# Spreading the keys with one broadcast product, and other PSUM banks for the first scores

## The chip, the cores and the metric

The kernel runs on the 8 cores of one Trainium2 chip, with no traffic between them. Each of the four sequences of the batch is worked on by two cores; both compute the two token groups up to the last layer norm of the transformer part, and each then does half of the tokens in the mixture of experts. The metric is the device time of the slowest core, in microseconds (us), as the median of several runs.

## The reference

The input is x with 4 sequences of 512 tokens of width 128, all in fp32. Four blocks follow each other, each added to x and normalised:

```
x = ln(x + cumulative_key_pooling(ln(x)))       # block 0
x = ln(x + clip(x @ sign(W) * scale + bias))    # block 1
for l in range(4):                              # block 2, causal linear attention, 16 heads of 8
    q, k, v = x @ Wq, x @ Wk, x @ Wv            # q, k through elu + 1
    att = causal(q k^T) v / (causal(q k^T) 1 + eps)
    x = ln(x + att @ Wo)
    x = ln(x + gelu(x @ W1) @ W2)
x = ln(x + moe(x))                              # 8 experts, the 128 best tokens each
```

The attention can be computed in chunks: within a chunk by masked scores, across chunks by a running state (the sum of k v^T per head).

## The kernel before, in words

The transformer part runs as 8 units, u = 0 to 7: layer u // 2, token group u % 2 (256 tokens each). Unit u does the attention of its own layer and group together with the feed-forward part of unit u - 1, so that the two fill each other's gaps. Every engine has its program written out by hand, in a fixed order; semaphores alone tie the engines together. Nothing is scheduled by a planner.

The attention of a unit has chunks of 32 tokens (NC = 8). With 16 heads of 8 features on 128 partitions, a chunk's scores are made by one 128x128 product: the keys, features on the partitions, are written four times side by side into `keys_g` ([128, 2, NC, 4, C]), copy g multiplied by column g of the 0/1 mask `same_g`, which keeps the heads whose number is g modulo 4; the queries are spread over `queries_j` in the same manner by four copies of 32 partitions (ACT, L761). The first half of the chunks is `scores(u, 0)`, the second `scores(u, 1)` (PE, L433). `spread_keys` (DVE, L1006) writes copies 0 to 2 of the keys as three products with a scalar column, `spread_last_keys` (POOL, L1293) copy 3. `sum_keys` (DVE, L1012) is a running sum of the keys over the tokens, `weigh_key_sums` (POOL, L1311) multiplies it by the queries into `qk_sum`, and `denominators` (PE, L439) sums that over each head. `states` (PE, L420) makes the k v^T products of all chunks, which `prefix_states` (DVE, L1018 to L1027) masks and sums up.

The order of one unit u from 2 to 7:

- PE: keys, values and queries projected (L393, L403, L399), five products that only keep the clock up (`keep_clock`, L329), keys transposed (L318), z1 of unit u - 1 transposed (L480), `states`, `mlp_up` of u - 1 (L491), `scores(u, 0)`, `denominators`, `mlp_down` of u - 1 (L501), `scores(u, 1)`, `attend_before` (L452), `attend_within` (L462), one `keep_clock`, z2 of u - 1 transposed (L510), `output` (L471).
- ACT: exponentials of keys and queries, the keys by token, `x1T` (L750), the four copies of the queries (L761), the GELU table loaded (L814), four GELUs (L766), the other table (L818), the denominators inverted (L772, L776), the statistics' roots, and xT (L786), the input of unit u + 1.
- DVE: residual sum y1 (L1051) and its statistics, values with bias (L999), keys (L985, L987), z1 (L886), queries (L992, L994), `sum_keys`, `spread_keys`, `prefix_states`, eight copies of the values (`spread_last_values`, L285), the first masked scores (L1034), y2 (L1063) and its statistics, the second masked scores, z2 (L886), the division into attT (L1045).
- POOL: `residual1` (L1316, L1320), `spread_last_keys`, `weigh_key_sums`, eight copies of the values (L285), `residual2`.

Unit 0 has no feed-forward part and has the end of block 1 in it. There DVE's order is: queries, residual and statistics of group 1, `sum_keys`, `spread_keys`, z of group 1 (L886), and `scores(0, 0)` also waits for xT of group 1. Unit 1 has its keys and queries made inside unit 0, behind the division (L1045): `spread_keys(1)` stands there, before `queries_map(1)` and y1.

PSUM has 8 banks of 512 fp32 columns. The states' products go to columns 256 to 319 of banks 1 to 4 (`kv_ps`). The scores take banks 3 and 4 whole (`s_ps`), so `scores(u, 0)` must wait until DVE has read the states (`s_kv`). Attention and output projection have the two halves of bank 5 (`o_ps`, `wo_ps`).

Of the kernel before, what the change touches and what calls it, by code (L numbers as in the profile page):

```python
# [14 lines left out]
T = S // G  # L15
# [6 lines left out]
C = 32  # L22
NC = T // C
# [8 lines left out]
UNITS = L * G  # L32
# [6 lines left out]
def build(nc, a, out):  # L39
    f32 = mybir.dt.float32  # L40
    ALU = mybir.AluOpType
# [4 lines left out]
    with ctx:  # L46
# [141 lines left out]
        kv_ps = bank[:, 1:1 + RT, T:T + NT * C]  # L188
        s_ps = [banks[3], banks[4]]
        o_ps, wo_ps = banks[5][:, 0:T], banks[5][:, T:2 * T]  # L190
        h_ps = [banks[6 + f // 2][:, f % 2 * T:(f % 2 + 1) * T] for f in range(NF)]
# [20 lines left out]
        def over_tiles(row):  # L212
# [32 lines left out]
                             "pe_z1T", "pe_h", "pe_y2", "pe_z2T"))  # L245
        s_qe, s_ke, s_qm, s_km, s_q, s_k, s_v, s_vg, s_vd, s_kg, s_kp, s_qj, s_ktm = (
            sem(n) for n in ("s_qe", "s_ke", "s_qm", "s_km", "s_q", "s_k", "s_v", "s_vg", "s_vd", "s_kg",
                             "s_kp", "s_qj", "s_ktm"))
        s_kv, s_kc, s_st, s_ks, s_qk, s_p, s_ld, s_iT, s_att = (
# [65 lines left out]
        def _(pe):  # L315
# [8 lines left out]

            def keep_clock(n, bank=4):


                for _ in range(n):
                    pe.matmul(banks[bank][:, 0:128], ident[:, :], ident[:, :], start=True, stop=True)  # L329
# [81 lines left out]
            def states(u):  # L411

                pe.wait_ge(s_ktm, u + 1)
                pe.wait_ge(s_v, u + 1)
                for t in range(NT):
                    for s in range(4):
# [7 lines left out]
            def scores(u, i):  # L424
                pe.wait_ge(s_kg, 3 * (u + 1))
                pe.wait_ge(s_kp, u + 1)
                pe.wait_ge(s_qj, 4 * (u + 1))
                pe.wait_ge(s_kv, u + 1)
                if u == 0:
                    pe.wait_ge(s_xT, G)  # L430
                for k in range(4):
                    n = 4 * i + k
# [144 lines left out]
            for u in range(UNITS + 1):  # L577
                if u < UNITS:
                    if u != 1:
                        project_keys(u)  # L580
                    project_values(u)
                    if u != 1:
                        project_queries(u)
                        keep_clock(5)
                if u == 0:
# [289 lines left out]
        def _(dve):  # L875
# [126 lines left out]
            def spread_keys(u):  # L1002

                dve.wait_ge(s_k, u + 1)
                for g in range(3):
                    dve.tensor_scalar(keys_g[:, u % 2, :, g, :], kT[:, u % 2].rearrange("p (n c) -> p n c", c=C),  # L1006
                                      same_g[:, g:g + 1], None, ALU.mult).then_inc(s_kg, 1)

# [100 lines left out]
            for u in range(UNITS + 1):  # L1109
# [14 lines left out]
                if u == 0:  # L1124
                    residual0(5)
                if u < UNITS:
                    sum_keys(u)
                    if u != 1:
                        spread_keys(u)
                if u == 0:  # L1130
# [106 lines left out]
        def _(pool):  # L1237
# [52 lines left out]

            def spread_last_keys(u):
                pool.wait_ge(s_k, u + 1)
                pool.tensor_scalar(keys_g[:, u % 2, :, 3, :], kT[:, u % 2].rearrange("p (n c) -> p n c", c=C),  # L1293
                                   same_g[:, 3:4], 1.0, ALU.mult, ALU.mult).then_inc(s_kp, 1)

            def spread_first_values(u):

                pool.wait_ge(s_v, u + 1)
                pool.wait_ge(s_kp, u + 1)
                pool.wait_ge(s_qk, u + 1)  # L1300
# [46 lines left out]
            for u in range(UNITS):  # L1347
                if u == 1:
                    spread_last_keys(u)
                if u:  # L1350
                    residual1(u - 1)
                if u != 1:
                    spread_last_keys(u)
                weigh_key_sums(u)
# [88 lines left out]
```

## Time and profile before

| | us |
|---|---|
| median of 3 runs | 190.96 |
| lowest and highest run | 189.75, 192.53 |
| profiled execution, its own time | 190.28 |
| profiled execution, span of its slowest core (core 4) | 188.5 |
| spans of all eight cores | 185.6 to 188.5 |

Times are of the slowest core. The span runs from the first to the last instruction of a core; the 1.8 us beside it lie around the program. PE is TensorE's matmul stream, PEld its weight loads, which overlap it; DVE is VectorE, ACT ScalarE, POOL GpSimd. Successive instructions of an engine overlap by up to 0.1 us, so durations add up to a little more than the time from start to start.

### The profile page before, as it was taken

To read this page: it belongs to the slowest core of one execution; us is meant where nothing else is said; L and a number is where in the kernel's file an instruction comes from. 1 tells how busy PE (TensorE), PEld (TensorE's weight loads), DVE (VectorE), ACT (ScalarE), POOL (GpSimd) and SP (SyncE) were. 2 spreads that over 40 slices of the span, in tenths; PEclk is the share of its full clock that TensorE was granted. 3 is DMA by queue.
4 is the path that set the end of the run, shared out by engine and by line. 5 is a ranking of instruction groups with operands and counts; after the bars stand their busy time and mean duration, and the time that the engine had idled before them with its cause. 6 is when DMAs were issued, how large, how long until landed. Compare 5 with 4: busy or idle time off the path is not lost.

```text
span 188.5 us, 6118 instructions; the slowest of 8 cores (185.6 to 188.5 us)
## 1 busy us (share of the span) xinstructions
PE 166.9 (89%) x2494; PEld 148.2 (79%) x2494; DVE 146.1 (78%) x458; ACT 107.3 (57%) x234; POOL 74.4 (39%) x169
## 2 busy tenths in 40 slices
PE   6486858699799899899899899899899999999992
PEld 6355538588798798798798798788788899999982
DVE  1388757989677987988988979979987373899954
ACT  3254343424954965956956956956936546552452
POOL 7960001751863813813814823833704334100020
PEclk9957558879999999999999999999999999999999
DMA  3999873995000000000000000000000000000000
GB/s 77 219 252 161 256 241 72 362 311 166 5 3 0 3 3 2 3 3 3 0 3 3 0 7 2 3 5 0 5 3 0 3 0 0 2 3 0 0 3 28
DMA packets 7852, 10.45 MB, mean 55 GB/s; under 512 B 1168, under 2 KB 4624, under 8 KB 7696
## 3 DMA queue, kind: packets, MB, share of 16 engines
q1 hardware_dynamic: 7824, 10.06, 19.9%
q8 instruction: 20, 0.33, 0.7%
q14 instruction: 8, 0.07, 0.1%
HBM read 9.93 MB, written 0.13 MB: 53 GB/s over the span
## 4 chain that ended last, share of the span: by engine, by line
PE 50%; DVE 33%; ACT 7%; issue 3%; DMA 3%; POOL 1%; SPq 1%; DVEq 0%; ACTq 0%
PE bank L433 8%; DVE keys_g L1006 7%; PE bank L501 7%; PE bank L550 6%; PE bank L543 5%; PE bank L452 4%; DMA x_in<-in_x 3%; PE bank L393 3%; PE bank L329 3%; PE bank L462 3%; DVE bn L878 3%; DVE k_sum L1012 2%; DVE z L886 2%; PE bank L403 2%; PE bank L439 2%
## 5 line engine op out<-in xcount | busy, mean ns | idle before, releaser
L329 PE MATMUL bank<-ident 128*128 128x128 f32 x172 | 26.8, 301 | 1.5 <-POOL ident L1244 1.5
L329 PEld LDWEIGHTS bank<-ident 128*128 128x128 f32 x172 | 24.5, 211 | 2.4 <-POOL ident L1244 1.5
L433 PEld LDWEIGHTS bank<-queries_j,keys_g 128*128 128x128 f32 x128 | 17.0, 205 | 6.3 <-DVE keys_g L1006 5.3
L433 PE MATMUL bank<-queries_j,keys_g 128*128 128x128 f32 x128 | 18.7, 293 | 3.6 <-DVE kv L1018 3.0
L285 POOL COPY values_g<-v_tm 32x64 f32<-32x64 f32 x64 | 17.4, 272 | 5.2 <-POOL qk_sum L1311 1.7
L664 ACT ACTIVATE lv<-mv,ln_eps 128x2 f32<-128x2 f32 (+1 forms) x24 | 7.1, 295 | 18.7 <-DVE mv L881 17.7
L1316 POOL TENSOR_TENSOR res<-z,rows_l 128x256 f32<-128x256 f32 x8 | 6.4, 802 | 28.3 <-DVE z L886 28.3
L851 ACT ACTIVATE hidden<-bank 128x512 f32<-128x512 f32 x16 | 9.5, 597 | 14.0 <-PE bank L543 14.0
L285 DVE COPY values_g<-v_tm 32x64 f32<-32x64 f32 x64 | 15.6, 244 | 2.0
L550 PE MATMUL bank<-we,hidden 128*128 128x128 f32 x128 | 17.1, 277 | 0.0
L543 PE MATMUL bank<-ownT,we 128*128 128x128 f32 x128 | 16.7, 276 | 0.0
L501 PEld LDWEIGHTS bank<-w,hidden 128*128 128x128 f32 x128 | 15.5, 192 | 0.9 <-ACT hidden L766 0.6
L501 PE MATMUL bank<-w,hidden 128*128 128x128 f32 x128 | 15.8, 276 | 0.2 <-ACT hidden L766 0.2
L491 PE MATMUL bank<-x1T,w 128*128 128x256 f32 x64 | 16.0, 392 | 0.0
L550 PEld LDWEIGHTS bank<-we,hidden 128*128 128x128 f32 x128 | 15.6, 192 | 0.0
L543 PEld LDWEIGHTS bank<-ownT,we 128*128 128x128 f32 x128 | 15.4, 192 | 0.0
L1006 DVE TENSOR_SCALAR keys_g<-kT,same_g 128x256 f32<-128x256 f32 x24 | 14.0, 637 | 0.0
L761 ACT ACTIVATE queries_j<-qT 32x256 f32<-32x256 f32 x32 | 13.1, 410 | 0.6
L491 PEld LDWEIGHTS bank<-x1T,w 128*128 128x128 f32 x64 | 11.5, 189 | 1.7 <-ACT x1T L750 0.2
L766 ACT ACTIVATE hidden<-bank,cols_l 128x256 f32<-128x256 f32 x32 | 12.7, 473 | 0.1
L1293 POOL TENSOR_SCALAR keys_g<-kT,same_g 128x256 f32<-128x256 f32 x8 | 4.0, 506 | 21.2 <-DVE kT L987 21.2
L1326 POOL TENSOR_TENSOR res<-z,rows_l 128x256 f32<-128x256 f32 x6 | 4.4, 726 | 19.3 <-DVE z L886 19.3
(190 smaller groups left out, 371.4 us busy)
## 6 DMA issues: line engine op xcount, KB each, us to landing
we<-in_we SPq DMA_DIRECT2D x1, 2048.0 KB, 13.8
rows_l<-in_rows_l SPq DMA_DIRECT2D x1, 1792.0 KB, 14.4
w<-in_w SPq DMA_DIRECT2D x1, 1024.0 KB, 17.7
w_qkv<-in_w_qkv SPq DMA_DIRECT2D x1, 768.0 KB, 7.5
x_in<-in_x SPq DMA_DIRECT2D x2, 128.0 KB, 4.1
w<-in_w SPq DMA_DIRECT2D x1, 256.0 KB, 5.9
w_o<-in_w_o SPq DMA_DIRECT2D x1, 256.0 KB, 15.3
rows<-in_rows SPq DMA_DIRECT2D x1, 192.0 KB, 12.6
```

What stands on the lines that cost most here:

```text
L285: return eng.tensor_copy(dst[:, :, r, :, g, :], src[:, :, :, g, :])
L329: pe.matmul(banks[bank][:, 0:128], ident[:, :], ident[:, :], start=True, stop=True)
L433: mm = pe.matmul(s_ps[i][:, k * 128:(k + 1) * 128], keys_g[:, u % 2, n, :, :], queries_j[:, u % 2, n, :, :], start=True, stop=True)
L452: pe.matmul(o_ps[q, n * C:(n + 1) * C], before, qT[q, u % 2, n * C:(n + 1) * C], start=(n == first), stop=False, skip_group_check=True)
L491: mm = pe.matmul(h_ps[f], w_1[:, layer(u), f * 128:(f + 1) * 128], x1T[:, u % 2], start=True, stop=True)
L501: mm = pe.matmul(y2_ps[:, t * 128:(t + 1) * 128], hidden[:, u % 2, f, t * 128:(t + 1) * 128], w_2[:, layer(u), f, :], start=(f == 0 and t ...
L543: mm = pe.matmul(u_ps[i % 3][:, f * 128:(f + 1) * 128], we_1[:, e, f * 128:(f + 1) * 128], ownT[:, g, :], start=True, stop=True)
L550: mm = pe.matmul(y_ps(i), h_e[:, i % 4, f * 128:(f + 1) * 128], we_2[:, i % E, f, :], start=(f == 0), stop=(f == NF - 1))
L761: act.activation(queries_j[q, u % 2, :, j, :], qT[q, u % 2].rearrange("p (n c) -> p n c", c=C), ACT.Copy).then_inc(s_qj, 1)
L766: act.activation(hidden[:, u % 2, f], h_ps[f], ACT.Gelu, bias=cols_l[:, layer(u), 6 + f:7 + f])\
L851: act.activation(h_e[:, i % 4, :], u_ps[i % 3][:, :], ACT.Gelu).then_inc(a_u, 1)
L1006: dve.tensor_scalar(keys_g[:, u % 2, :, g, :], kT[:, u % 2].rearrange("p (n c) -> p n c", c=C), same_g[:, g:g + 1], None, ALU.mult).then_i ...
```

## The change

`keys_g` is written by one DVE instruction of 1024 elements a partition: the keys of a chunk, broadcast over the four copies, times the four columns of `same_g`, broadcast over chunks and tokens. POOL's product, its semaphore `s_kp` and the waits for it go. On DVE the spread keys come before the running sum (also in unit 0). The scores get banks 5 and 3, attention and output projection bank 4. `scores(u, 0)` no longer waits for `s_kv`, which `scores(u, 1)` does now; `states(u)` waits for `s_y1`, as it shares bank 4 with the output projection. `keep_clock` writes to bank 5, and units 2 to 7 have one of its five products less. On POOL the old product stood before the weighed key sums, in unit 1 before `residual1`.

```diff
-        s_ps = [banks[3], banks[4]]
-        o_ps, wo_ps = banks[5][:, 0:T], banks[5][:, T:2 * T]
+        s_ps = [banks[5], banks[3]]
+        o_ps, wo_ps = banks[4][:, 0:T], banks[4][:, T:2 * T]
...
-            def keep_clock(n, bank=4):
+            def keep_clock(n, bank=5):
...
                 pe.wait_ge(s_v, u + 1)
+                if u:
+                    pe.wait_ge(s_y1, u)
...
             def scores(u, i):
-                pe.wait_ge(s_kg, 3 * (u + 1))
-                pe.wait_ge(s_kp, u + 1)
+                pe.wait_ge(s_kg, u + 1)
                 pe.wait_ge(s_qj, 4 * (u + 1))
-                pe.wait_ge(s_kv, u + 1)
+                if i:
+                    pe.wait_ge(s_kv, u + 1)
...
-                        keep_clock(5)
+                        keep_clock(4 if u else 5)
...
             def spread_keys(u):
 
                 dve.wait_ge(s_k, u + 1)
-                for g in range(3):
-                    dve.tensor_scalar(keys_g[:, u % 2, :, g, :], kT[:, u % 2].rearrange("p (n c) -> p n c", c=C),
-                                      same_g[:, g:g + 1], None, ALU.mult).then_inc(s_kg, 1)
+                keys = kT[:, u % 2].rearrange("p (n c) -> p n c", c=C)
+                dve.tensor_tensor(keys_g[:, u % 2], keys.unsqueeze(2).broadcast_to([128, NC, 4, C]),
+                                  same_g[:, :].unsqueeze(1).unsqueeze(3).broadcast_to([128, NC, 4, C]), ALU.mult)\
+                    .then_inc(s_kg, 1)
...
+                if u < UNITS and u != 1:
+                    spread_keys(u)
                 if u < UNITS:
                     sum_keys(u)
-                    if u != 1:
-                        spread_keys(u)
...
-            def spread_last_keys(u):
-                pool.wait_ge(s_k, u + 1)
-                pool.tensor_scalar(keys_g[:, u % 2, :, 3, :], kT[:, u % 2].rearrange("p (n c) -> p n c", c=C),
-                                   same_g[:, 3:4], 1.0, ALU.mult, ALU.mult).then_inc(s_kp, 1)
-
             def spread_first_values(u):
 
                 pool.wait_ge(s_v, u + 1)
-                pool.wait_ge(s_kp, u + 1)
```

## Rows read from the trace of the kernel before

**Rows 1.** The page, busy time by engine, with its share of the span

```profile
PE 166.9 (89%) x2494; PEld 148.2 (79%) x2494; DVE 146.1 (78%) x458; ACT 107.3 (57%) x234; POOL 74.4 (39%) x169
```

**Rows 2.** Spans of the cores and their mean granted clock

```profile
core 4: 188.5 us, clock 0.946
core 5: 185.7 us, clock 0.970
```

**Rows 3.** The waits: who for whom, us in total, times, longest

```profile
PEld bank L433 <- DVE keys_g L1006: 5.3, 6, 0.9
...
PE bank L433 <- DVE kv L1018: 3.0, 6, 0.5
```

**Rows 4.** Busy time by stretch: from:to, length, engines, granted clock, DMA

```profile
87.96:101.74 13.78, 13.06 (x259) 11.56 (x258) 12.20 (x38) 9.82 (x21) 6.43 (x14) 1.00 0.01 1
```

**Rows 5.** Timeline of a steady unit, PE and ACT: start, duration, engine, line

```profile
87.06 1.28 PE L329 MATMUL bank<-ident 128*128 128x128 f32 x10
...
89.37 1.72 ACT L761 ACTIVATE queries_j<-qT 32x256 f32<-32x256 f32 x4
...
89.71 1.59 PEld L491 LDWEIGHTS bank<-x1T,w 128*128 128x128 f32 x8
...
91.10 1.28 ACT L814 ACT_TABLE_LOAD   x1
...
92.16 0.97 PEld L433 LDWEIGHTS bank<-queries_j,keys_g 128*128 128x128 f32 x8 [0.86 <-DVE keys_g L1006]
...
92.39 1.57 ACT L766 ACTIVATE hidden<-bank,cols_l 128x256 f32<-128x256 f32 x4
...
93.05 0.30 PEld L439 LDWEIGHTS bank<-qk_sum,same_head 128*128 128x128 f32 x2
...
93.38 1.97 PEld L501 LDWEIGHTS bank<-w,hidden 128*128 128x128 f32 x16
...
95.27 0.97 PEld L433 LDWEIGHTS bank<-queries_j,keys_g 128*128 128x128 f32 x8
...
98.27 0.25 PEld L510 LDWEIGHTS bank<-ident,z 128*128 128x128 f32 x2
```

**Rows 6.** The same unit, DVE and POOL

```profile
89.11 0.71 DVE L1012 TENSOR_TENSOR_SCAN k_sum<-ones,kT 128x256 f32<-128x256 f32 x1
...
89.42 0.93 POOL L1320 TENSOR_TENSOR res<-res,shift 128x256 f32<-128x256 f32 x1
...
89.75 1.97 DVE L1006 TENSOR_SCALAR keys_g<-kT,same_g 128x256 f32<-128x256 f32 x3
90.33 0.52 POOL L1293 TENSOR_SCALAR keys_g<-kT,same_g 128x256 f32<-128x256 f32 x1
90.81 0.75 POOL L1311 TENSOR_TENSOR qk_sum<-qT,k_sum 128x256 f32<-128x256 f32 x1
...
91.78 2.54 POOL L285 COPY values_g<-v_tm 32x64 f32<-32x64 f32 x8 [0.22 <-POOL qk_sum L1311]
...
92.88 1.95 DVE L285 COPY values_g<-v_tm 32x64 f32<-32x64 f32 x8
...
97.34 0.60 DVE L886 TENSOR_SCALAR z<-y,mv,rs 128x128 f32<-128x128 f32 x2
...
98.16 0.42 DVE L1045 TENSOR_TENSOR attT<-bank,inv_T 128x256 f32<-128x256 f32 x1 [0.22 <-PE bank L462]
```

**Rows 7.** Single lines: duration in ns, least/median/largest, first and last start

```profile
L1165 DVE TENSOR_TENSOR gate_t<-gate_e,gate_inv x1: 191/191/191, 160.3 to 160.3; 128x32 f32<-128x32 f32 x1
...
L1034 DVE TENSOR_TENSOR probs<-bank,causal x16: 658/686/692, 40.0 to 138.2; 128x512 f32<-128x512 f32 x16
```

**Rows 8.** Timeline of units 0 and 1, DVE

```profile
33.33 1.33 DVE L1006 TENSOR_SCALAR keys_g<-kT,same_g 128x256 f32<-128x256 f32 x3
...
34.58 0.59 DVE L886 TENSOR_SCALAR x<-y_b,mv,rs 128x128 f32<-128x128 f32 x2
...
42.83 0.87 DVE L1006 TENSOR_SCALAR keys_g<-kT,same_g 128x256 f32<-128x256 f32 x3
```

More of the change, by code:

```diff
@@ L245, in build @@
                              "pe_z1T", "pe_h", "pe_y2", "pe_z2T"))
-        s_qe, s_ke, s_qm, s_km, s_q, s_k, s_v, s_vg, s_vd, s_kg, s_kp, s_qj, s_ktm = (
+        s_qe, s_ke, s_qm, s_km, s_q, s_k, s_v, s_vg, s_vd, s_kg, s_qj, s_ktm = (
             sem(n) for n in ("s_qe", "s_ke", "s_qm", "s_km", "s_q", "s_k", "s_v", "s_vg", "s_vd", "s_kg",
-                             "s_kp", "s_qj", "s_ktm"))
+                             "s_qj", "s_ktm"))
         s_kv, s_kc, s_st, s_ks, s_qk, s_p, s_ld, s_iT, s_att = (
@@ L1347, in _ @@
             for u in range(UNITS):
-                if u == 1:
-                    spread_last_keys(u)
                 if u:
                     residual1(u - 1)
-                if u != 1:
-                    spread_last_keys(u)
                 weigh_key_sums(u)
```

## The prediction, made before the changed kernel was run

> **What bounds the kernel now.** I read the page first. PE is busy 89% of the span and DVE 78% [rows 1], so in the body of the kernel a microsecond is worth having only where PE waits. The spans of the cores come second: the slowest core has 188.5 us at a mean granted clock of 0.946, core 5 has 185.7 us at 0.970 [rows 2]. That is how much the start, where the clock is not yet full, is worth by itself. Third, the waits. Two of them belong to the line of the scores (L433): its weight loads wait 5.3 us for DVE's last `keys_g` (6 times, at most 0.9 us), its matmuls 3.0 us for `kv`, the scaled states (6 times, at most 0.5 us) [rows 3]. These are one gap, seen by two queues of the same engine: it comes once in each of units 2 to 7, and a unit lasts 13.78 us at full clock [rows 4]. Removing it looks like 6 x 0.9 = 5.3 us, and the change aims exactly there.
>
> Then I read the timeline of one such unit, PE with ACT [rows 5] and DVE with POOL [rows 6], to see what would be late next. PE's last weight load of `mlp_up` ends at 89.71 + 1.59 = 91.30; the scores' first load starts at 92.16. Behind it come the denominators (93.05), `mlp_down` (93.38), and from there PE has no gap until the transposition of the next input at 98.27. So 93.38, the start of `mlp_down`, fixes the length of the unit. ACT has no gap either: four spread copies of the queries from 89.37 to 91.09, a table load from 91.10 to 92.38, then four GELUs in 1.57 us. `mlp_down` needs the first two. Each lasts 0.47 us and the starts lie (1.57 - 0.47) / 3 = 0.37 us apart, so the second ends at 92.39 + 0.37 + 0.47 = 93.23. That is only 0.15 us before `mlp_down` starts today.
>
> **What the one instruction costs.** Three DVE products of 256 elements and one of POOL (0.52 us) [rows 6] become one DVE product of 1024 elements. The trace has no such form. A product with a broadcast innermost operand, 32 elements, takes 0.191 us (L1165); 512 elements take 0.686 us (L1034) [rows 7]; 256 take 0.42 us (L1045) [rows 6]. The slopes are (0.42 - 0.191) / 224 = 1.02 ns and (0.686 - 0.42) / 256 = 1.04 ns an element, so 1024 cost 0.686 + 512 x 1.03 = 1.21 us. The bound above is the slowest DVE stream here, the running sum L1012: 256 elements in 0.71 us, about 0.15 of it fixed, 2.2 ns each, so 2.4 us. The bound below is the uncontended rate of the old form, 0.87 us for three [rows 8], 1.16 for four. I take 1.21: L1165 has the same operands in kind. The old three take 1.97 us in a steady unit, as each meets a POOL instruction (L1320, L1293, L1311) and ends some 0.15 us after it [rows 6].
>
> **Units 2 to 7, the scores.** The new product takes the place of the running sum, 89.11, and ends at 90.3 (the old key products: 89.75 + 1.97 = 91.72). The states no longer matter to the first scores. They still wait for the last query copy, at 91.09, and for PE itself, at 91.30. So they start at about 91.32 instead of 92.16, 0.84 us earlier: the whole gap closes. They then last 0.89 us (92.16 to 93.05), and the denominators could be loaded at 92.21 if `qk_sum` is there.
>
> **What is late next.** For `mlp_down` the second GELU is, at 93.23, with some 0.05 us to PE. The change moves nothing ahead of it in ACT's queue: `x1T` waits for the transposed z1, which DVE writes before both moved instructions. `mlp_down` starts at 93.28; its stream has no long denominator matmuls before it, so its loads should take 16 x 0.111 = 1.78 us instead of 95.27 - 93.38 = 1.89 (0.89 / 8 is 0.111). The second scores come 0.10 + 0.11 = 0.2 us earlier. That is the most that a unit can gain: of the gap of 0.86 us, the rest reappears in front of `mlp_down`.
>
> **What DVE's tail takes back.** The running sum follows the product, at 90.3 instead of 89.11, and POOL's `residual1` (L1320) is in its way. The row shows L1320 with 0.93 us beside the running sum, where POOL's product of the same size, L1311, takes 0.75, and key products of 0.65 us beside POOL where 0.29 do without [rows 6, 8]. Taken as exclusive use of reading: L1320, issued at 89.42, waits until 90.3 and ends near 90.9; the running sum ends at 91.5; `qk_sum` (0.75) at 92.3. The denominators then start at 92.35, still in front of the GELU at 93.23, and 0.9 us of margin remains. DVE's products of the states end about where they did, but POOL's value copies (L285, from 91.78 today) begin 0.7 us later and now lie beside all eight of DVE's. DVE's eight take 1.95 us from 92.88, three quarters of it beside POOL's, which end at 94.32; with all eight near POOL's pace I count up to 0.3 us more. The masks and `y2` come some 0.2 us later, z2 ends at 98.1 instead of 97.94, and `attT` starts at 98.1 against 98.16 now. PE needs z2 at 98.07 at the earliest, so this fits, but the output projection behind `attT` gains only 0.06 us instead of 0.2. A unit thus gains between 0.06 and 0.2 us; I take the middle, 0.13, and 6 x 0.13 = 0.8 us. The Trainium skill (SBUF — State Buffer, Who interferes with whom) says that a DVE instruction with two SBUF inputs and a reading GpSimd instruction block each other for a whole instruction. By it the gain would be 6 x 0.06 = 0.4 us, without any blocking 6 x 0.2 = 1.2. The rows of L1320 agree with the rule; no row has it with a DVE instruction this long.
>
> **Units 0 and 1.** In unit 0 DVE goes from key products to z of the second group (34.58), which PE waits for [rows 8]. There 1.33 us become 1.21 and the running sum stays, a gain of 0.1, but `qk_sum` now starts between the two halves of z instead of a microsecond before, and may hold the second back by up to 0.45 us (0.75 less what is left of the first). Between -0.1 and +0.35, I take +0.2. In unit 1 the keys are spread behind the division, on the path to `y1`, with POOL idle: 1.21 against 0.87, a loss of 0.35 us. Nothing hides it.
>
> **Costed at nothing.** The states' new wait for the residual sum: DVE writes `y1` before kT and z1, which both precede the states. If it were late, PE would stand by that much. The banks: only the order of waits changes. One pair of clock keepers less in units 2 to 7: five pairs take 1.28 us [rows 5], so 0.26 us of PE each, in front of the transposed keys; it saves nothing as long as z1 is what the transpositions end on, and at most 0.26 us a unit otherwise. POOL's dropped product is off the path.
>
> **Sum.** -0.8 + 0.2 + 0.35 = -0.25 us. The profiled execution took 190.28 us (span 188.5 and 1.8 around it), which gives 190.0. It lies 0.68 us below the median of the three runs, 190.96, so against that median I forecast 190.7 us: no change that can be told.
>
> **Rivals.**
> Rival one, the gap is gained whole. If ACT's GELUs were not what `mlp_down` waits for, each of six units would gain 0.84 us: -5.0 + 0.55 = -4.5 us, 186.5. For it speaks the table of waits [rows 3]; against it ACT's row without a gap until 93.96 [rows 5]. Chance 0.08, part of it not quite over 2%.
> Rival two, slower: the long product delays DVE's tail. If the broadcast streams at the running sum's pace (2.4 us), the running sum ends near 92.6, `qk_sum` at 93.4 and `mlp_down` starts at 93.75; `y2` slips by some 1.2 us and z2 ends near 99.1, PE's transposition comes 0.7 us and the output projection 0.9 us late. Six units lose 5 us, unit 0 1.2 and unit 1 1.5: +7.7, or 198.7. It decides from where DVE's tail is over 0.2 us late, which is about the forecast's own lateness; past that a unit pays in full, and 2% is reached at 0.5 us a unit (a product of 1.7 us, or as much blocking by POOL). For it: DVE is the other busy engine and the tail has little slack. Against it: L1165. Chance 0.12, half of it under 2%.
> Rival three, the start decides. The clock is granted late and differently from core to core, and the slowest core is that with the lowest mean; shifts of 0.3 us in units 0 and 1 could move it by up to the 2.8 us between cores 4 and 5 [rows 2], either way: 187.9 to 193.5. Chance 0.08.
> Forecast, net between -1.5 and +1.0 us: 0.72.
>
> **Numbers.** 2% of 190.96 is 3.8 us, about what a measurement of this kernel can tell from no change. Faster by over 2%: 0.07, rival one but for its edge. Slower by over 2%: 0.08, from rivals two and three. Within 2%: 0.85. The range is 188.3 to 193.3: the forecast's own -1.5 and +1.0, the runs' scatter of about 1.5 us, and rivals two and three in their smaller forms.
>
> **What would show it.** Right: scores starting 0.8 us earlier against L766, a new wait of PE for `hidden` of some 0.6 us before L501, six times; the product at 1.2 to 1.3 us; L1320 near 1.5 us; no key product on POOL; a unit of 13.6 to 13.75 us. Wrong: a unit under 13.5 us (the GELUs did not bind), PE waiting for `qk_sum` or for z2 (rival two), or the product far from 1.2 us. The unit 1 loss should be seen as 0.35 us between the division and `y1`.

## The result, and the profile after

The changed kernel takes 191.82 us, median of 12 runs (190.09 to 192.65), beside 190.92 for the kernel before on the same chip: a ratio of 1.0056, 95% interval 1.003 to 1.0082. That is within 2%, but it is a small loss of some 1.1 us by that ratio, where a gain of 0.25 us was forecast. In some executions of either kernel the cores of one die keep a lower clock throughout (206.5 us in one of the twelve of the kernel before); ratios and means leave such runs out. The profiled execution took 190.09 us. Its spans:

```profile
core 0: 185.9 us, clock 0.968
core 1: 188.4 us, clock 0.952
...
core 4: 188.1 us, clock 0.945
core 5: 188.3 us, clock 0.952
```

The slowest span, 188.4, is that of before, 188.5 [rows 2]; the difference is in the others. Before, the cores lay from 185.6 to 188.5, now seven of eight lie at 187.8 or above. Over all cores of the runs the mean span is 187.30 before (96 runs on three chips, whose own means lie within 0.05 of each other) and 188.36 after (11 runs), +1.06, which is the ratio's 0.56%, and the mean granted clock falls from 0.9584 to 0.9480. I use these two means beside each ratio below: the time is that of the worst of eight cores, and hides what the other seven do.

A steady unit of core 1, from the windows of the changed kernel (the columns are those of [rows 4]):

```profile
57.59:71.17 13.58, 13.21 (x255) 11.43 (x256) 12.24 (x34) 9.93 (x22) 6.22 (x13) 1.00 0.01 2
71.17:84.92 13.75, 13.38 (x263) 11.56 (x264) 12.42 (x35) 9.93 (x22) 6.65 (x14) 1.00 0.01 3
84.92:98.50 13.58, 13.25 (x255) 11.47 (x256) 12.24 (x34) 9.95 (x22) 6.57 (x14) 1.00 0.01 2
```

13.58 and 13.75 take turns, where it was 13.78 [rows 4]. The unit itself is faster, so the loss lies elsewhere. The timeline of the third of these units, PE and ACT, answers to [rows 5]:

```profile
89.26 1.72 ACT L763 ACTIVATE queries_j<-qT 32x256 f32<-32x256 f32 x4
...
89.51 1.59 PEld L493 LDWEIGHTS bank<-x1T,w 128*128 128x128 f32 x8
...
91.00 1.28 ACT L816 ACT_TABLE_LOAD   x1
...
91.13 1.08 PEld L435 LDWEIGHTS bank<-queries_j,keys_g 128*128 128x128 f32 x8
...
92.30 1.57 ACT L768 ACTIVATE hidden<-bank,cols_l 128x256 f32<-128x256 f32 x4
...
93.19 1.86 PEld L503 LDWEIGHTS bank<-w,hidden 128*128 128x128 f32 x16 [0.64 <-ACT hidden L768]
```

The scores no longer wait: they start at 91.13, right behind `mlp_up` (89.51 + 1.59 = 91.10), and 1.17 us ahead of the GELUs where it was 0.23. PE then stands 0.64 us before `mlp_down` (L503), for the second GELU. Over the kernel the wait table has this line seven times:

```profile
PEld bank L503 <- ACT hidden L768: 4.4, 7, 0.6
```

So the 5.3 us of [rows 3] became 4.4 us. DVE and POOL, answering to [rows 6]:

```profile
89.02 1.25 DVE L1008 TENSOR_TENSOR keys_g<-kT,same_g 128x1024 f32<-128x1024 f32 x1
...
89.32 1.52 POOL L1317 TENSOR_TENSOR res<-res,shift 128x256 f32<-128x256 f32 x1
...
90.18 1.21 DVE L1015 TENSOR_TENSOR_SCAN k_sum<-ones,kT 128x256 f32<-128x256 f32 x1
...
91.47 0.73 POOL L1308 TENSOR_TENSOR qk_sum<-qT,k_sum 128x256 f32<-128x256 f32 x1 [0.63 <-DVE k_sum L1015]
```

The three instructions take turns. POOL's residual sum, issued 0.30 us behind DVE's product, ends at 90.84, 0.57 us after the product (89.02 + 1.25 = 90.27); DVE's running sum, begun meanwhile, ends at 91.39, 0.55 us after the residual sum. `qk_sum` ends at 92.20 and is in time. The Trainium skill (SBUF — State Buffer, Who interferes with whom) has a DVE instruction with two SBUF inputs and a GpSimd instruction that reads SBUF exclude each other; the trace agrees, with 1.52 against 0.93 us for the residual sum [rows 6].

**Where the time went.** I cut each core's span at its first projection, at the first transposed input of unit 2 (`xT`), at that of unit 7, and at the last `y1`. The ranges are over the eight cores of each profile:

| stretch | before, us | after, us |
|---|---|---|
| first projection to xT of unit 2 (units 0 and 1) | 29.0 to 29.4, mean 29.2 | 30.3 to 31.2, mean 30.9 |
| xT of unit 2 to xT of unit 7 (five units) | 69.1 to 69.3 | 68.2 to 68.5 |
| xT of unit 7 to its y1 | 14.5 to 14.6 | 14.7 to 14.8 |
| from there to the end | 47.4 to 47.5 | 47.4 to 47.6 |

In means the sum is +1.73 - 0.87 + 0.19 = +1.05 us, close to the difference of the run means, 1.06. (The spans of these profiled cores differ by 0.84 in the mean, since the part ahead of the first projection, which the change doesn't touch, took 0.2 us less in the second profile.) The whole loss is in units 0 and 1. There the timeline of core 1 shows, beside [rows 8]:

```profile
32.34 1.19 DVE L1008 TENSOR_TENSOR keys_g<-kT,same_g 128x1024 f32<-128x1024 f32 x1
33.45 0.69 DVE L1015 TENSOR_TENSOR_SCAN k_sum<-ones,kT 128x256 f32<-128x256 f32 x1
34.05 1.03 DVE L888 TENSOR_SCALAR x<-y_b,mv,rs 128x128 f32<-128x128 f32 x2
34.28 0.72 POOL L1308 TENSOR_TENSOR qk_sum<-qT,k_sum 128x256 f32<-128x256 f32 x1 [21.93 <-DVE k_sum L1015]
35.14 0.44 PE L318 MATMUL bank<-ident,x 128*128 128x128 f32 x2 [1.39 <-DVE x L888]
...
42.42 0.42 DVE L1048 TENSOR_TENSOR attT<-bank,inv_T 128x256 f32<-128x256 f32 x1 [0.37 <-PE bank L464]
42.76 1.22 DVE L1008 TENSOR_TENSOR keys_g<-kT,same_g 128x1024 f32<-128x1024 f32 x1
44.62 0.41 DVE L1054 TENSOR_TENSOR y<-bank,res 128x256 f32<-128x256 f32 x1
...
46.77 0.58 PE L482 MATMUL bank<-ident,z 128*128 128x128 f32 x2 [0.64 <-DVE z L888]
...
48.42 0.75 PE L422 MATMUL bank<-v_tm,keys_tm 32*32 32x32 f32 x64 [1.07 <-ACT keys_tm L757]
```

The normalised x of group 1 (L888) takes 1.03 us for its two halves where it took 0.59: the second half meets `qk_sum`. PE stands 1.39 us for it where core 4 of before stood 1.11. In unit 1 `y1` (L1054) starts 2.20 us after `attT`, and PE stands 0.64 us for z1, where the kernel before has 0.31. As delays of these instructions that is 0.3 + 0.35 us. It doesn't make 1.73, and the fourth experiment below shows that the rest of unit 0 gives back more than the 0.3.

The rest is the clock. Here are two cores at which the clock had first risen to 2.4 GHz equally late, 2.3 and 2.4 us after the first projection. First core 5 of before, then core 0 of after, busy time by stretch, with the granted clock third from the end:

```profile
30.00:34.00 4.00, 2.38 (x75) 1.95 (x76) 3.93 (x13) 2.43 (x7) 2.44 (x7) 1.00 1.03 358
34.00:38.00 4.00, 3.70 (x76) 3.21 (x75) 3.75 (x9) 1.36 (x3) 3.30 (x6) 1.00 0.99 291
```

```profile
30.00:34.00 4.00, 2.05 (x55) 1.61 (x42) 3.95 (x8) 2.43 (x7) 1.68 (x4) 1.00 1.08 332
34.00:38.00 4.00, 4.00 (x19) 3.82 (x20) 2.83 (x9) 0.89 (x2) 3.61 (x9) 0.57 0.96 286
```

PE is idle a little longer between 30 and 34 us, 1.95 against 1.62 us, and right after it the clock is at 1.2 GHz (0.57 in the row, a mean over both levels): the scores and denominators take PE 4.1 us from the first start to the last end, where they take 2.5 on the other core. The Trainium skill (TensorE: Matmul & The Clock Gate, HAM oscillation — how this bites in real kernels) describes falls of the clock behind waits between groups of matmuls. This trace agrees in that, with its 0.57; but the waits described there are for DMA, and here they are for other engines and none of PE's in unit 0 is over 1.4 us. The same in unit 1, core 7 of before and core 7 of after, both with the first rise 1.1 us after the first projection:

```profile
44.00:48.00 4.00, 2.63 (x75) 2.02 (x74) 2.06 (x7) 3.83 (x9) 2.57 (x4) 1.00 0.03 6
48.00:52.00 4.00, 4.00 (x32) 3.82 (x31) 3.19 (x10) 3.84 (x8) 3.49 (x11) 1.00 0.00 0
```

```profile
44.00:48.00 4.00, 2.30 (x72) 1.66 (x72) 2.09 (x6) 3.83 (x9) 2.50 (x3) 0.97 0.01 4
48.00:52.00 4.00, 4.00 (x17) 3.44 (x16) 2.68 (x11) 2.59 (x6) 3.49 (x10) 0.60 0.01 2
```

When the clock first rises differs from core to core and run to run. To see whether this is luck or rule, I put together the cores of all profiles whose units 0 and 1 are written alike, but for the banks in some of the upper rows: the kernel before with the first two experiments below, and the changed kernel with the third and eighth.

| units 0 and 1 as in | first rise after first projection, us | cores | of them at 1.2 GHz again in unit 0, in unit 1 | first projection to xT of unit 2, us |
|---|---|---|---|---|
| before | 1.0 to 1.8 | 16 | 16, 1 | 29.0 to 29.5; the one with both 31.0 |
| before | 2.0 to 3.9 | 8 | 0, 0 | 29.0 to 29.9 |
| after | 1.1 to 2.1 | 7 | 7, 7 | 31.2 to 31.8 |
| after | 2.4 to 4.3 | 17 | 16, 1 | 30.3 to 31.0; the one with unit 1 alone 31.5 |

But for one core of either kernel, these 48 show one pattern: wherever the clock first rises, the changed kernel has one more stretch at 1.2 GHz, unit 1's where the rise is early, unit 0's where it is late. At an equal first rise its two units are some 2.2 us longer in the early rows and some 1.2 in the late ones (30.3 against 29.2 at 2.4 and 2.3 us). The stretch in unit 1 costs 1.6 us of it: from `y1` to xT of unit 2 the cores take 14.6 us with it and 13.0 without. What the stretch in unit 0 costs, the fourth and fifth experiments show.

### The profile page after: what moved, and what is told of

It reads as the page before. It is cut to its first block, busy times and chain, and to the rows that moved or that the text cites. A ratio compares the mean times of both kernels' runs of the same rounds, so it can differ in the third digit from the quotient of the medians.

```text
span 188.4 us, 6047 instructions; the slowest of 8 cores (185.9 to 188.4 us)
## 1 busy us (share of the span) xinstructions
PE 167.1 (89%) x2482; PEld 146.9 (78%) x2482; DVE 146.7 (78%) x442; ACT 108.1 (57%) x234; POOL 74.0 (39%) x161
## 4 chain that ended last, share of the span: by engine, by line
PE 52%; DVE 21%; ACT 18%; issue 3%; DMA 2%; POOL 1%; SPq 1%; DVEq 0%
PE bank L503 7%; PE bank L329 6%; PE bank L552 6%; PE bank L545 5%; ACT queries_j L763 5%; PE bank L435 5%; ACT L816 4%; PE bank L454 4%; PE bank L393 3%; ACT hidden L768 3%; PE bank L318 3%; PE bank L464 3%; DVE bn L880 3%; DMA x_in<-in_x 2%; PE bank L403 2%
## 5 line engine op out<-in xcount | busy, mean ns | idle before, releaser
L329 PE MATMUL bank<-ident 128*128 128x128 f32 x160 | 25.6, 304 | 1.7 <-POOL ident L1247 1.5
L329 PEld LDWEIGHTS bank<-ident 128*128 128x128 f32 x160 | 23.4, 215 | 2.7 <-POOL ident L1247 1.5
L503 PEld LDWEIGHTS bank<-w,hidden 128*128 128x128 f32 x128 | 15.1, 191 | 4.4 <-ACT hidden L768 4.4
L435 PE MATMUL bank<-queries_j,keys_g 128*128 128x128 f32 x128 | 17.8, 285 | 0.6 <-ACT xT L712 0.6
L1313 POOL TENSOR_TENSOR res<-z,rows_l 128x256 f32<-128x256 f32 x8 | 6.4, 804 | 29.3 <-DVE z L888 29.3
L503 PE MATMUL bank<-w,hidden 128*128 128x128 f32 x128 | 16.5, 281 | 1.6 <-ACT hidden L768 1.6
L285 DVE COPY values_g<-v_tm 32x64 f32<-32x64 f32 x64 | 15.1, 236 | 2.0
L1308 POOL TENSOR_TENSOR qk_sum<-qT,k_sum 128x256 f32<-128x256 f32 x8 | 5.8, 727 | 25.7 <-DVE k_sum L1015 25.7
L1037 DVE TENSOR_TENSOR probs<-bank,causal 128x512 f32<-128x512 f32 x16 | 10.8, 677 | 0.8 <-PE bank L435 0.6
L1317 POOL TENSOR_TENSOR res<-res,shift 128x256 f32<-128x256 f32 x8 | 10.6, 1322 | 1.1
## 6 DMA issues: line engine op xcount, KB each, us to landing
rows_l<-in_rows_l SPq DMA_DIRECT2D x1, 1792.0 KB, 14.9
```

The costliest lines, as they stand in the source:

```text
L285: return eng.tensor_copy(dst[:, :, r, :, g, :], src[:, :, :, g, :])
L435: mm = pe.matmul(s_ps[i][:, k * 128:(k + 1) * 128], keys_g[:, u % 2, n, :, :], queries_j[:, u % 2, n, :, :], start=True, stop=True)
L503: mm = pe.matmul(y2_ps[:, t * 128:(t + 1) * 128], hidden[:, u % 2, f, t * 128:(t + 1) * 128], w_2[:, layer(u), f, :], start=(f == 0 and t ...
L1037: dve.tensor_tensor(probs[:, u % 2, 4 * i:4 * i + 4, :], s_ps[i][:, :].rearrange("p (t d) -> p t d", d=128), causal[:, :, :], ALU.mult).th ...
L1317: pool.tensor_tensor(res1[:, p], res1[:, p], over_tiles(shift_1[:, layer(u), :]), ALU.add)\
```

## The experiments

My theory at this point (A) was that the banks and the wait bring the gain in the steady units, that the product adds nothing there, and that it costs in units 0 and 1; theory B put the greater part of that cost on the clock. Ratios are against the kernel before on the same chip, 5 rounds, unless said otherwise.

**1. The banks and the wait alone.** The kernel before with this, and with what the other use of the banks needs (`keep_clock` in bank 5, `states` behind `s_y1`); it keeps all five pairs of clock keepers in each unit:

```
+        s_ps = [banks[5], banks[3]]
+        o_ps, wo_ps = banks[4][:, 0:T], banks[4][:, T:2 * T]
...
+                if i:
+                    pe.wait_ge(s_kv, u + 1)
```

> The kernel before with only the PSUM part of the change: scores in banks 5 and 3, attention and output projection in bank 4, no wait of the first scores for the states. The keys are spread in the old way. Theory (the GELUs of ACT bound a unit once the first scores move): the scores then start with the last key product, about 0.45 us earlier, and mlp_down starts on the second GELU all the same, so a unit gains the same 0.2 us as with the whole change: from the first to the last xT 68.3 us instead of 69.2; units 0 and 1 unchanged; ratio 0.994 to 0.996. Rival (the long product brought the gain): 68.9 to 69.2 us and a ratio of 0.999 to 1.001.

Measured: 0.9982 (0.9952 to 1.0011), 189.94 us, mean span 186.83. Five units took 68.1 to 68.5 us, the whole gain without the product, and the stretch behind them 14.6 us as before, not 14.8: in the steady units the product gives nothing and loses 0.2 us at their end. The waits of a unit of core 0:

```profile
89.60 0.97 PEld L436 LDWEIGHTS bank<-queries_j,keys_g 128*128 128x128 f32 x8 [0.48 <-DVE keys_g L1009]
...
91.10 1.86 PEld L504 LDWEIGHTS bank<-w,hidden 128*128 128x128 f32 x16 [0.31 <-ACT hidden L769]
```

The old spreading, no longer behind the states' bank, leaves 0.48 us in front of the scores and 0.31 in front of `mlp_down`; the changed kernel has 0 and 0.64. It is much the same gap, cut in two. The ratio is a little above what was expected: some cores had a stretch at 1.2 GHz near 180 us as well (48.4 instead of 47.5 us from the last `y1` to the end), for which I have no cause.

**2 and 3. Each half of the spreading.** The changed kernel with the old spreading in units 0 and 1 (second), and with it in units 2 to 7 (third):

```
+                if u < G:        # third kernel: u >= G
+                    for g in range(3):
+                        dve.tensor_scalar(keys_g[:, u % 2, :, g, :], ...)
```

> The changed kernel with the old way of spreading keys (three products on DVE behind the running sum, one on POOL) in units 0 and 1 alone. Theory (the whole change gains 0.9 us in units 2 to 7 and loses more in units 0 and 1): the stretch of units 2 to 7 stays at 68.3 us, the part up to the first xT goes back to the length of before, ratio 0.994 to 0.996. Rival (the loss has nothing to do with how units 0 and 1 spread their keys, but is a chance position of the clock's drops in the profile or comes from the banks): ratio stays at 1.003 to 1.006.

> The changed kernel with the old way of spreading keys in units 2 to 7, the new one in units 0 and 1. Theory A (the loss is the length of DVE's path: 0.35 us in unit 1, up to 0.35 in unit 0): start longer by 0.4 to 0.8 us on cores with the same clock; with the gain of the banks in units 2 to 7 the ratio is 0.997 to 1.000. Theory B (the longer idle time of PE in unit 0 also costs clock: more time at 1.2 GHz while PE is busy): start longer by 1.5 to 2 us, mean clock of the cores lower than before by about 0.005, ratio 1.004 to 1.008.

Measured: the second 1.0019 (0.9987 to 1.005), 190.71 us, mean span 187.09; the third 1.0084 (1.0054 to 1.0115), 191.82 us, mean span 188.53, clock 0.9453. The third keeps the loss with no new spreading in the steady units, so the loss is in units 0 and 1; they take 30.9 us in the mean, as in the changed kernel, which is theory B's length. The second's ratio lies between the two ranges given for it, and its mean span 1.3 us below the changed kernel's. The second has the start of before back (first projection to `y1` 16.1 to 17.0, `y1` to xT 13.0), but misses its expectation: its five units took 68.9 in the mean, not 68.3. PE pauses in the probabilities' product without waiting for anything that the profile shows:

```profile
122.34 0.26 PE L465 MATMUL bank<-probs,values_g 128*32 128x32 f32 x4 [0.34 <-issue]
```

The unit around it took 14.13 us. The branches of this kernel lay out its instructions otherwise; that this is the cause is only argued.

**4 and 5. PE's idle time filled.** The changed kernel, and the first experiment, with five more pairs of clock keepers (matmuls of the identity into an unused bank, about 1.3 us by [rows 5]) ahead of the transposition for which PE stands in unit 0. Nothing is moved, and nobody waits for what they write.

```
-                    keep_clock(4, 5)
+                    keep_clock(9, 5)
```

> The changed kernel with nine instead of four products that keep the clock in unit 0, in PE's idle time before it transposes the second group (1.2 us more of PE work, in a gap of 1.4 us). Theory B (the loss is clock, given away by that gap): fewer or shorter stretches at 1.2 GHz behind it, start shorter by 1 to 2 us than in the changed kernel, ratio 0.993 to 1.000. Theory A (path length alone): start within 0.3 us of the changed kernel's, ratio 1.004 to 1.008.

> The kernel with only the PSUM part (e1_banks_only) and nine instead of four clock keepers in unit 0. If both findings hold and add up (the banks gain 0.2 us a unit, the filled gap keeps the clock up), units 2 to 7 take 68.2 us from first to last xT, the start is 0.3 to 0.6 us shorter than before, and the ratio is 0.991 to 0.996. If the filling only repairs what the long product breaks, it is that of e1_banks_only, 0.998, or worse by the added work.

Measured: the fourth 1.003 (0.9999 to 1.0061), 190.95 us; mean span 186.74 and clock 0.9576, where the changed kernel has 188.36 and 0.9480. The edit removes nothing that anyone waits for and adds work, and the mean core is 1.6 us faster than in the changed kernel, faster even than in the kernel before. No core shows 1.2 GHz in unit 0, where before has six. The ratio lies between the ranges of theories B and A, so by itself it decides nothing: three cores, those with a first rise at 3.1 us or later, now fall in unit 1 instead, and one of them is the slowest. Their two units take 30.8 to 30.9 us, hardly less than in the changed kernel at such a first rise (30.9 to 31.0); the gain is that of the other five.

```profile
core 0: 185.7 us, clock 0.962
core 1: 185.6 us, clock 0.961
core 2: 185.6 us, clock 0.963
...
core 4: 189.0 us, clock 0.952
```

The fifth: 0.9972 (0.9946 to 0.9997), 189.80 us, mean span 186.38, clock 0.9601, no fall in units 0 and 1 at all; just above its expectation.

With these two kernels unit 0 can be compared while the clock stays up. In us after the first projection:

| core | first rise | x of group 1 transposed | `attT` | `y1` |
|---|---|---|---|---|
| before, core 5 | 2.3 | 7.5 | 14.2 | 16.2 |
| fifth (old product), core 6 | 2.1 | 7.4 | 14.1 | 16.1 |
| fourth (new product), core 2 | 2.1 | 7.8 | 13.7 | 15.9 |
| changed kernel, core 0, with its stretch at 1.2 GHz | 2.3 | 7.9 | 15.2 | 17.3 |

The new product does bring x 0.35 us late, but `attT` 0.4 us early. What held it before were DVE's value copies ahead of the masked scores. First core 5 of before, then core 2 of the fourth:

```profile
31.99 2.73 POOL L285 COPY values_g<-v_tm 32x64 f32<-32x64 f32 x8 [0.16 <-POOL qk_sum L1311]
33.85 3.71 DVE L285 COPY values_g<-v_tm 32x64 f32<-32x64 f32 x8
34.80 0.79 POOL L1289 TENSOR_TENSOR res<-x,rows 128x256 f32<-128x256 f32 x1
...
38.43 0.96 PE L462 MATMUL bank<-probs,values_g 128*32 128x32 f32 x64 [0.72 <-DVE probs L1034]
```

```profile
34.06 2.55 POOL L285 COPY values_g<-v_tm 32x64 f32<-32x64 f32 x8
35.15 2.38 DVE L285 COPY values_g<-v_tm 32x64 f32<-32x64 f32 x8
```

The eight copies take 3.71 us where most of them lie beside POOL's sums, and 2.38 beside POOL's copies; that the sums are the cause is not tested. With unit 1's 0.35 us counted in, units 0 and 1 of the new product are some 0.2 us shorter than those of the old as long as the clock stays up (28.9 against 29.1 us to xT of unit 2). So the whole +1.73 is clock, and some 0.2 more. A stretch at 1.2 GHz in unit 0 costs the changed kernel 1.4 us at a late first rise (17.3 against 15.9 in the table) and 1.0 at an early one (`y1` at 16.6 against 15.5, core 7 of each). It cost the kernel before 0.4 (16.1 in its core 7, 15.7 in core 4 of the fifth, both with the first rise at 1.1 us), where PE waited for DVE's masked scores without it.

**6 and 7. The two paths.** The changed kernel with unit 1's product moved behind z1 (sixth), and with x of group 1 normalised ahead of the running sum in unit 0 (seventh):

```
-                if u < UNITS and u != 1:        # sixth
+                if u < UNITS:
                     spread_keys(u)
...
+                if u == 0:                      # seventh
+                    norm0(5)
                 if u < UNITS:
                     sum_keys(u)
-                if u == 0:
-                    norm0(5)
```

> The changed kernel with the product of unit 1 moved from behind the division to behind z1 of unit 0 (the place it has in the other units). Theory A (path): y1 of unit 0 comes 0.35 us earlier, as much as the product took longer there. Theory B (clock): with the shorter wait of PE ahead of z1 in unit 1, the stretch at 1.2 GHz near 48 to 51 us goes from the cores that have it, and the mean clock rises by 0.002 or more. Time: ratio 1.001 to 1.004 to the kernel before; if unit 1 is without effect, 1.006 to 1.009.

> The changed kernel with the normalisation of group 1 in unit 0 ahead of the running sum instead of behind it. Theory (in unit 0, POOL's qk_sum holds back the second half of z, and PE's wait before the second group costs clock): the two halves take 0.59 us again instead of 1.03, PE's gap there falls from 1.4 us to under 0.6, the stretch at 1.2 GHz near 37 us is missing on most cores, mean clock 0.955 or more, ratio 0.995 to 1.000. If the loss is not made in that gap: clock stays near 0.948, ratio 1.002 to 1.006.

Measured: the sixth 1.0015 (0.998 to 1.0049), 190.95 us. `attT` to `y1` is 1.86 us instead of 2.20: the 0.35 us come back. Its clock part failed: PE's wait for z1 is 0.31 us again, as before, and three cores still fall in unit 1, the three with the first rise at 1.1 us. So the length of that wait alone does not decide it. The seventh 0.9973 (0.9942 to 1.0004), 189.57 us, mean span 186.57:

```profile
32.73 0.60 DVE L888 TENSOR_SCALAR x<-y_b,mv,rs 128x128 f32<-128x128 f32 x2
33.24 0.69 DVE L1015 TENSOR_TENSOR_SCAN k_sum<-ones,kT 128x256 f32<-128x256 f32 x1
...
33.38 0.44 PE L318 MATMUL bank<-ident,x 128*128 128x128 f32 x2 [0.42 <-DVE x L888]
```

Both halves take 0.60 again, PE stands 0.42 instead of 1.39 us, and no core falls in unit 0. Of 1.8 us of mean span gained, 0.6 to 0.7 are the path (`y1` 14.9 us after the first projection in core 1, 15.5 in core 7 of the fourth, neither with a stretch at 1.2 GHz in unit 0) and the rest the clock. Five cores now fall in unit 1, where PE's wait for z1 has become 0.87 us.

**8. What is late behind the GELU.** One query copy less on ACT brings the GELUs forward. The kernel leaves out a quarter of the spread queries in units 2 to 7.

```
+                        if u < G or j < 3:
                             spread_queries(u, j)
```

> The changed kernel without the fourth copy of the queries in units 2 to 7 (a quarter of the scores' right-hand side is left out: the heads of the last 32 partitions then use old queries). ACT's chain ahead of the GELUs is 0.43 us shorter. If ACT alone bounds a unit, units shrink by 0.4 us, to 13.2 us. My theory: mlp_down starts 0.4 us earlier, but DVE's tail (masks, y2, z2) is late next, and a unit gains 0.05 to 0.2 us: 13.4 to 13.55 us, from first to last xT 67.4 to 68.1 us. If ACT does not bind, nothing changes.

Measured over 3 rounds: 1.0075 (1.0049 to 1.01), 191.68 us. In a unit of core 0, `mlp_down` starts 7.81 us after the unit's xT, where the changed kernel's unit above has 8.27, and the wait in front of it is 0.19 instead of 0.64 us:

```profile
92.62 1.86 PEld L503 LDWEIGHTS bank<-w,hidden 128*128 128x128 f32 x16 [0.19 <-ACT hidden L768]
```

The five units gain only 0.3 to 0.5 us more, 67.9 to 68.0, and PE waits for DVE's masked scores (L1038) in front of L464. So behind ACT stands DVE's tail, at most 0.1 us a unit later. The ratio itself stays at the changed kernel's, as its units 0 and 1 are the same.

**9. The filler that before had, taken out.**

```
-                    keep_clock(4, 5)
```

> The kernel before without the four clock keepers of unit 0 (L601); nothing else is changed, and no result depends on them. They lie in PE's idle time, so by path length alone nothing moves: mean span of all cores and ratio unchanged, 0.999 to 1.001. Clock theory (what PE leaves idle in unit 0 is paid back as time at 1.2 GHz): mean clock falls from 0.958 to 0.952 or less, the mean span of the cores grows by 0.5 us or more, ratio 1.003 to 1.008, with less work to do.

Measured: 1.0017 (0.9983 to 1.0051), 190.80 us, mean span 187.67 (+0.37), clock 0.9521. Less work, and slower in the mean: the direction is the clock theory's, the size below it, and the interval of the ratio still holds 1. The profile says why. All eight cores fall in unit 0, six of them with a first rise at some 2.0 us or later, where the kernel before never does (second row of the table); but their stretch to xT is 29.5 to 30.0 us, some 0.4 us more than without, and unit 1 keeps its clock.

**10 to 14. Putting it together.** The tenth is the sixth and seventh in one (unit 0: product, x, running sum; unit 1: product behind z1). The eleventh is the first with x ahead of the spreading; the twelfth adds four pairs of keepers ahead of the first scores. The thirteenth is the tenth with this, the fourteenth is the changed kernel with the first part of it alone:

```
+                if u == 1:
+                    keep_clock(4)
...
-                    keep_clock(0)
+                    keep_clock(2)
```

> The changed kernel with both moves of the earlier runs at once: in unit 0 z of group 1 ahead of the running sum, in unit 1 the product behind z1. The two losses were found apart; if they add up, mean span of the cores 186.2 us or less (changed kernel 188.4, z first 186.6, late product 187.5), ratio 0.992 to 0.997. If the late product gives nothing once z is first: as e7_z_first, 0.997.

> The kernel with only the PSUM part, with the old three key products, and in unit 0 the order running sum, z of group 1, key products. PE's wait for z in unit 0 goes (z would be there at 33.9 instead of 35.2 us, PE is free at 34.1); a wait of some 0.7 us for the last query copy and xT on ACT is left behind it. Start 0.5 to 1 us shorter than before, mean span 186.2 or less (e1_banks_only 186.8), ratio 0.991 to 0.996.

> As e11_banks_z with four clock keepers in what PE waits for xT in unit 0 (1 us). Clock theory: mean clock up by 0.002 or more against e11, mean span 0.2 to 0.5 us less, ratio 0.989 to 0.994. Path length alone: as e11 or up to 0.3 us longer, as the keepers may end after xT is there.

> As e10_after_moves, with four clock keepers in unit 1 behind the transposed z1 (PE waits 1.06 us there for ACT's keys by token) and two in unit 0 before the first scores (a wait of 0.62 us). Clock theory: the stretch at 1.2 GHz near 46 to 50 us, which six of eight cores of e10 have, goes; mean clock up by 0.004 or more, mean span of the cores 185.4 or less (e10 185.96), ratio 0.988 to 0.993. If that stretch does not answer to the gap of unit 1: as e10, 0.995, or 0.1 us more.

> The changed kernel with the four clock keepers in unit 1 alone. Clock theory: unit 0's stretch near 37 us stays, the second one near 48 us goes from the cores that have it: share of core runs with a mean clock under 0.948 falls from 0.40 to under 0.2, mean clock up by 0.003 or more, ratio 1.001 to 1.004. Rival (the clock after unit 0 depends on unit 0 alone): clock and ratio as in the changed kernel, 1.005 to 1.008.

| | ratio, 95% interval | median us | mean span, us | clock | cores at 1.2 GHz in unit 0, in unit 1 |
|---|---|---|---|---|---|
| 10 | 0.995 (0.9926 to 0.9974) | 189.61 | 185.96 | 0.9557 | 0, 6 |
| 11 | 0.9977 (0.9951 to 1.0003) | 190.12 | 186.73 | 0.9572 | 1, 0 |
| 12 | 0.9948 (0.9924 to 0.9971) | 189.59 | 186.49 | 0.9597 | 1, 0 |
| 13 | 0.9871 (0.9836 to 0.9906) | 189.27, before 191.74 | 185.10, before 187.39 | 0.960, before 0.9584 | 1, 0 |
| 14 | 0.9995 (0.9958 to 1.0032) | 191.94, before 191.74 | 187.32, before 187.39 | 0.9554 | 7, 0 |

The last two ran on another chip, whose cores 0 to 3 have a lower clock in the kernel before too (0.949 against 0.958), and the spans and clocks in their rows are those of its cores 4 to 7, before and after alike. (Over all eight cores it is 185.9 against 188.0 us for the thirteenth, and 188.0 against 188.0 for the fourteenth.) The tenth adds up: the two moves give 2.4 us of mean span, though six cores fall in unit 1. The eleventh missed: x comes 0.6 us earlier than in the first experiment, but DVE's value copies, 3.6 us, still stand ahead of the masked scores, for which PE now waits 1.47 us, and `y1` is no earlier at an equal first rise (16.2 against 16.0 us at 2.0). The twelfth came out just above its range, the thirteenth just below its range and the fourteenth below its own. The fourteenth's other expectation, the share of cores with a mean clock under 0.948, came out as 0.11 on cores 4 to 7 (0.43 in the changed kernel) but as 0.35 on all eight.

In the thirteenth and fourteenth no core falls in unit 1 any more, where the kernels without these keepers have six and two; in the fourteenth unit 0 is as it was, seven of eight. What the keepers fill is PE's wait in front of the states (L422). It is 1.06 us in the kernel before as in the changed one, and the tenth, which has it too, hardly waits for z1 at all (0.16 us at most). Core 4 of the fourteenth:

```profile
47.17 1.06 PE L329 MATMUL bank<-ident 128*128 128x128 f32 x8
48.39 0.75 PE L422 MATMUL bank<-v_tm,keys_tm 32*32 32x32 f32 x64 [0.16 <-ACT keys_tm L759]
```

The thirteenth is the best version by its ratio, 1.3% ahead of the kernel before. That is against the kernel before on its own chip, from five runs; whether it beats the tenth and twelfth was not measured on one chip (189.27 us beside 189.61 and 189.59).

## Why the prediction was wrong

**The product.** Right: 1.19 to 1.25 us where 1.21 was worked out.

**The scores, and what is late next.** Right: the whole gap closes, and the new wait of PE is for the second GELU, 0.64 us where 0.6 was given.

**What DVE's tail takes back.** Right in its mechanism, mis-sized: the residual sum 1.52 us (about 1.5 given), the running sum held behind it, `qk_sum` at 92.20 (92.3 given). The gain of a unit, taken at 0.13 from bounds of 0.06 and 0.2, is 0.17: -0.9 over five units. With the last unit's stretch +0.2 us longer, it makes -0.7 against the -0.8 of the sum. All of that gain comes from the banks and the wait, by the first experiment. The eighth experiment shows that DVE's tail does stand where the step put it, right behind ACT.

**Unit 1's path.** Right, 0.35 us, taken back by the sixth experiment.

**Unit 0's path.** The delay it names is there: `qk_sum` holds the second half of x by 0.44 us of the 0.45 allowed for, and x is 0.3 us late where 0.2 was taken. What the step leaves out is what comes behind x: DVE's value copies get 1.3 us shorter, and `attT` is 0.4 us early while the clock stays up. Units 0 and 1 together, given as +0.55, measure about -0.2 as path.

**The failed step: the sum adds units 0 and 1 as lengths of path, and sets nothing for the clock.** Their terms, +0.55, measured +1.73, and of that the clock is about 1.9: one more stretch at 1.2 GHz on nearly every core, and a stretch in unit 0 that costs 1.0 to 1.4 us where it cost 0.4. The fourth experiment gives the price without moving anything: 1.6 us of mean span for 1.3 us of filler. The prediction had this cause in its third rival, at a chance of 0.08, but as something that could go either way by the luck of the cores. The table shows that in these two units it went one way, at any time of the first rise. Where a shift falls on a core does matter, as the rival said, but for whether the added stretch is unit 0's or unit 1's. The page of the profile had shown PE less than full in units 0 and 1, and the two added idle times were in my own terms; what was missing was to ask what an idle time costs beyond itself there.

**How far the cause is shown.** For unit 0 the idle time ahead of x decides: shorter (seventh) or filled (fourth, fifth) no core falls there, and with the keepers taken out (ninth) all eight do. (In each of the eleventh to thirteenth one core falls all the same, later in the unit.) For unit 1 the wait for z1, the one that the change made longer, is not what decides alone: it is 0.31 us in the sixth and at most 0.16 in the tenth, and three and six cores fall. Filling the wait in front of the states, which the change left at 1.06 us, ends those falls. That the changed kernel falls there at an early first rise (7 of 7 cores, before 1 of 16) is thus measured, but what tips it is not shown.

**Rivals one and two.** Both fell. The GELUs did bind, and the product did not stream at the running sum's pace.

**What stays open.** The pauses of PE in the second experiment, the stretch near 180 us in the first (it comes in single cores of most of the later kernels as well), what tips the clock in unit 1, and why DVE's value copies in unit 0 took 3.7 us in one order and 2.4 in the other.

## What to carry to other kernels

Before closing a gap of one engine, find what else would be late there and by how little: here ACT's second GELU stood 0.15 us behind, so that 0.86 us of gap were worth 0.17. Where PE is not full, a few tenths of a microsecond of added idle time can cost a microsecond through the clock, so count PE's idle time there beside the path, and fill it with idle matmuls that nobody waits for. Compare path lengths on cores with the same clock: here two late instructions looked like +0.65 us, and the path as a whole had become shorter. Where eight cores fall differently, judge an edit by the mean span and clock of all of them before the slowest.

## What the hardware showed that was not expected

- A DVE product of 1024 elements with both operands broadcast took 1.19 to 1.25 us, where the slope of the shorter products (1.03 ns an element) gives 1.21: the broadcasts cost nothing that shows.
- A running sum of 256 elements took 0.69 us alone and 1.21 us with POOL's residual sum begun ahead of it, which itself took 1.52: a short POOL instruction caught between two DVE ones makes the second DVE one late too.
- A normalisation, an instruction with one large input, was held by a POOL product as well: its two halves took 1.03 us beside `qk_sum` and 0.60 without.
- Work added to PE made the mean core faster: about 1.3 us of idle matmuls gave 1.6 us.
- A stretch at 1.2 GHz in one and the same place cost 0.4 us where PE had a wait for DVE behind it, and 1.0 to 1.4 us where it had none.
